# A two-layer attention and expert kernel: the first layer's projections and keys by halves of the sequence, keys placed by ScalarE, and the second layer's first scores split by pieces of the keys

### What is the reference?

```python
x = L0_attn_x                                  # (8, 512, 128) float32, one sequence a core
xn = _layernorm(x)
s = _L0_attn_ref(xn, Wq, Wk, Wv, Wo)           # 16 heads of 8, rotary q and k, causal softmax
g = _silu(xn + chosen_expert(xn))              # 8 experts, the one with the highest gate score
x = x + s * g
xn = _layernorm(x)
s = _L1_attn_ref(xn, ..., slopes)              # 16 heads of 8, biases, scores + slope * distance, no mask
g = _silu(_L1_ffn_ref(xn, Wg, W1, W2))         # 8 experts 128 -> 256 -> 128, weighted sum of the top 2
x = x + s * g
```

### What was edited?

The first layer's projections, rotary products, splits into high and low part and selections go by halves of the tokens. The keys are no longer copied to `k_rows` and moved by transfers: ScalarE writes each member's 32 partitions straight from PSUM to `k_heads`, four instructions a group and half; only the second half of the second layer's keys of groups 1 to 3 still goes by four transfers. Group 0's queries are read out by VectorE. `k_heads` is zeroed by ScalarE from a tile of zeros in place of GpSimd, and so are the ones of the second layer's values. The first layer's scores for the first half of the queries wait for the first half of the keys alone. In the second layer the first half's scores are taken by pieces of the keys: a bank holds two query blocks against one half of the keys, each with its own maximum, and VectorE merges the two. The load of `places` is issued ahead of `expert0`, not with the late loads. The nominal load times, ranks and slacks of the scheduler are new, so the order of all engines changes.

```diff
-S_PARTS = ([[[(1, 0), (0, 256)]], [[(3, 0)], [(2, 0)]]], [[[(HALF * t + n, 0)] for n in range(HALF)] for t in HALVES])
+S_PARTS = ([[[(1, 0), (0, 256)]], [[(3, 0)], [(2, 0)]]], [[[(n, HCOLS * n) for n in range(HALF)] for _ in HALVES], [[(HALF + n, 0)] for n in range(HALF)]])
+def sel_reader(n, g):
+    return DVE if n == "q" and g == 0 else ACT_E
+def placed_at_once(l, n, g, t):
+    return n == "k" and (l == 0 or t == 0 or g == 0)
+def by_piece(l, t):
+    return l == 1 and t == 0
+def key_pieces(l, t):
+    return HALVES[:t + 1] if l == 0 else HALVES
...
-WARM_GAP = 0.344
+WARM_GAP = 0.305
...
+    "places": (("places", SEQ),),
     "expert0": (("expert0", E * D),),
-    "places": (("places", SEQ),),
...
-LATE = ("places", "w1", "w2")
+LATE = ("w1", "w2")
...
                 if kind == "kz":
-                    g, t = step[2:]
...
+                    moved = [g for g in range(GROUPS) if not placed_at_once(1, "k", g, t)]
...
                     for m in range(MEMBERS):
                         rows = slice(ROWS * m, ROWS * m + ROWS)
-                        sp.dma_start(k_heads[rows, g, m, c].bitcast(F32), k_rows[rows, g, c].bitcast(F32)).then_inc(k_moved[l, g, t], 16)
+                        sp.dma_start(k_heads[rows, moved[0]:, m, c].bitcast(F32), k_rows[rows, moved[0]:].bitcast(F32)).then_inc(k_moved, 16)
...
                 elif kind == "proj":
-                    for h in HALVES if l == 0 else (t,):
-                        pe.wait_ge(*W.emptied(("xnT", l, h)))
+                    pe.wait_ge(*W.emptied(("xnT", l, t)))
...
                 elif kind == "s":
-                    pe.wait_ge(*W.emptied(("sel", l, "q", g, t if l else 0)))
-                    for piece in PIECES[l]:
-                        pe.wait_ge(k_moved[l, g, piece], 16 * MEMBERS)
+                    pe.wait_ge(*W.emptied(("sel", l, "q", g, t)))
+                    for piece in (i,) if by_piece(l, t) else key_pieces(l, t):
+                        if placed_at_once(l, "k", g, piece):
+                            pe.wait_ge(*W.emptied(("sel", l, "k", g, piece)))
+                        else:
+                            pe.wait_ge(k_moved, 16 * MEMBERS)
                     W.take(pe, step)
                     for qb, c in S_PARTS[l][t][i]:
-                        n = keys_of(l, qb)
-                        mm = pe.matmul(bank[:, c:c + n], q_rows[:, g, P * qb:P * qb + P], k_heads[:, g, m, 0:n],
+                        keys = cols_of(i) if by_piece(l, t) else slice(0, keys_of(l, qb))
+                        mm = pe.matmul(bank[:, c:c + keys.stop - keys.start], q_rows[:, g, P * qb:P * qb + P], k_heads[:, g, m, keys],
                                        start=True, stop=True)
...
                 elif kind == "sel":      # ScalarE
...
+                            for m in range(MEMBERS):
+                                rows = slice(ROWS * m, ROWS * m + ROWS)
+                                ins = nc.scalar.activation(k_heads[rows, g, m, c], W.bank(step)[rows, c], ACT.Identity,
+                                                           bias=col["minus_rows"][rows])
...
+                elif kind == "zero":
+                    nc.scalar.copy(k_heads[:, g, 2 * i:2 * i + 2, :], warm_in[:].unsqueeze(1).to_broadcast([P, 2, SEQ])).then_inc(heads_zeroed.sem, 1)
...
+                    if by_piece(l, t):   # VectorE, step "s"
+                        ins = dve.tensor_reduce(piece_max[:, i, g, :, m], W.bank(step)[:].rearrange("p (k n) -> p k n", k=HALF),
+                                                AX.X, ALU.max)
...
+                elif kind == "mx":
+                    dve.tensor_tensor(row_max[:, g, b], piece_max[:, 0, g], piece_max[:, 1, g], ALU.max).then_inc(max_merged.sem, 1)
...
-                if kind == "zero":       # GpSimd
-                    nc.gpsimd.memset(k_heads[:, step[2]].bitcast(F32), 0.0).then_inc(heads_zeroed.sem, 1)
```

More of the change, by code:

```diff
@@ L94 @@
 SWITCH, RELOAD, DRAIN = 0.1, 0.105, 0.17
-LOADED = {"x0": 3.2, "x1": 3.4, "qk": 4.8, "rope": 6.8, "rows": 7.8, "gatev": 8.1, "expert0": 12.0, "second": 10.1,
-          "places": 34.0, "w1": 38.0, "w2": 42.0}
+LOADED = {"x0": 3.9, "x1": 4.2, "qk": 5.2, "rope": 7.9, "rows": 9.0, "gatev": 10.3, "second": 12.0, "places": 13.0,
+          "expert0": 14.0, "w1": 45.0, "w2": 50.0}
 XE_FROM = 0.475
@@ L100 @@
 SHARE_OP = 12
-WARM_GAP = 0.344
+WARM_GAP = 0.305
 WARM_COLUMNS = 384
 WARM_FROM, WARM_PRODUCT, COLD_PRODUCT = 1.2, 0.163, 0.3
-SLACK = {PE: 0.004, ACT_E: 0.0, DVE: 0.042, POOL: 0.017, SP: 0.0}
-STICK = 0.0
+SLACK = {PE: 0.035, ACT_E: 0.131, DVE: 0.0, POOL: 0.338, SP: 0.0}
+STICK = 0
 RANK = {
[5 rows of a table removed]
-    "slopes": 62.96, "gating": (-23.4, 33.24), "tail": (91.19, 47.8), "reader": (-53.45, -34.53), "piece": 57.22,
-    "kz": (28.3, 61.84), "zero": 25.41, "ones": (-26.74, 104.82),
[5 rows of a table added]
+    "hid": -9.08, "slopes": 140.65, "gating": (-121.4, 57.24), "tail": (69.36, 214.99),
+    "reader": (-102.41, -15.87), "piece": 99.62, "kz": 108.04, "early": -32.71, "later": 30.36, "zero": 92.5,
+    "ones": (-185.95, 185.3),
 }
@@ L129, in work @@
     for g in range(GROUPS):
-        add(("zero", 0, g), RANK["zero"] + g, [], (POOL, 1.85))
+        for i in range(2):
+            add(("zero", 0, g, i), RANK["zero"] + 2 * g + i, [], (ACT_E, 1.03))
     for l in LAYERS:
-        add(("ones", l), RANK["ones"][l], [], (POOL, 1.85))
+        add(("ones", l), RANK["ones"][l], [], (POOL, 1.85) if l == 0 else (ACT_E, 1.85))
         b, soon = RANK["layer"] * l, RANK["reader"][l]
@@ L138, in work @@
             add(("xnT", l, t), r, [(("xn", l, t), DVE)], (PE, 0.22), (ACT_E, 0.373))
[L139 to L142, removed]
+        for t in HALVES:
+            piece = RANK["piece"] * t if l else RANK["later"] * t
+            turned = [(("xnT", l, t), ACT_E)] + (["second"] if l else [])
             for i, n in enumerate("qk"):
@@ L157, in work @@
                     add(("lo", l, n, t), r + 0.8 + RANK["lo"][l], [(("hi", l, n, t), ACT_E)], (DVE, 0.42))
+        for t in PIECES[l]:
+            piece = RANK["piece"] * t
+            wide = 1.0 if l == 0 else 0.5
+            turned = [(("xnT", l, h), ACT_E) for h in (HALVES if l == 0 else (t,))] + (["second"] if l else [])
             add(("gate", l, t), b + piece + RANK["gate"][l], turned + ["gatev"], (PE, 0.85 * wide), (DVE, 0.19), reader=b + piece + soon)
@@ L193, in work @@
             add(("v", l, t), b + piece + RANK["v"][l], turned + ["gatev"], (PE, 0.85 * wide), (ACT_E, 0.16 + 0.427 * wide), reader=b + piece + soon)
-            todo[("v", l, t), ACT_E][1].append((("ones", l), POOL))
+            todo[("v", l, t), ACT_E][1].append((("ones", l), ACT_E if l else POOL))
+        for t in HALVES:
+            piece = RANK["piece"] * t if l else RANK["later"] * t
             for g in range(GROUPS):
                 for n in "qk":
-                    r = b + (piece + RANK["chain"][l] + 2 if g == 0 else MEMBERS * g + RANK["sel"][l])
-                    reader = DVE if n == "k" and g == 0 else ACT_E
+                    r = b + (piece + RANK["chain"][l] + 2 if g == 0 else MEMBERS * g + RANK["sel"][l] + (0 if l else piece))
+                    reader, split = sel_reader(n, g), placed_at_once(l, n, g, t)
+                    each = (0.33 if reader == DVE else 0.16 if (l, n) == (0, "q") else 0.26) + 0.214
@@ L210, in work @@
-        before = {"s": None, "st": None, "pv": None}
+                        (PE, 0.32 if (l, n) == (1, "k") else 0.215),
+                        (reader, each + (MEMBERS - 1) * (each - OVERLAP[reader]) if split else each), reader=r + soon)
+                    needs = todo[("sel", l, n, g, t), reader][1]
+                    if split:
+                        needs += [(("st", 0, g, 1, i, m), PE) for i in range(len(T_PARTS[0][1])) for m in range(MEMBERS)] if l else \
+                                 [(("zero", 0, g, i), ACT_E) for i in range(2)]
+                    elif n == "q" and l == 1:
+                        needs.append((("mT", 0, g, t), DVE))
@@ new lines, in work @@
+            if l == 1:
+                if t:
+                    add(("kz", 1, t), b + piece + RANK["kz"],
+                        [(("sel", 1, "k", g, t), sel_reader("k", g)) for g in range(GROUPS) if not placed_at_once(1, "k", g, t)]
+                        + [(("st", 0, g, 1, i, m), PE) for g in range(GROUPS) for i in range(len(T_PARTS[0][1])) for m in range(MEMBERS)],
+                        (SP, 0.7 * MEMBERS), (QUEUE, 2.3))
+        before = {"s0": None, "s1": None, "st": None, "pv": None}
@@ L217, in work, with rows_for @@
         for n, (t, g) in enumerate(sequence):
-            pieces = PIECES[l]
-            rows = [(("sel", l, "q", g, t if l else 0), ACT_E)] + [(("kz", l, g, piece), QUEUE) for piece in pieces]
+            pieces = key_pieces(l, t)
+            def rows_for(i):
+                keys = (i,) if by_piece(l, t) else pieces
```

(73 more changed lines are left out.)

68 lines of the change are left out of this document (33 added, 35 removed), and 10 rows, old and new, of the table RANK.

### What did one profiled run look like?

One profiled execution on the slowest core, in us unless ns is written; L12 is line 12 of the kernel. 1 busy time (PEld: TensorE's weight loads), 2 busy tenths in 40 slices (PEclk: granted clock), 3 DMA queues, 4 the chain that ended last, 5 costly groups with the idle time before them and its releaser, 6 DMA issues.

```text
span 194.1 us, 3959 instructions; the slowest of 8 cores (187.0 to 194.1 us)
## 1 busy us (share of the span) xinstructions
PE 167.4 (86%) x1245; PEld 124.3 (64%) x1245; DVE 119.1 (61%) x347; ACT 93.6 (48%) x212; POOL 54.3 (28%) x92
## 2 busy tenths in 40 slices
PE   7419995958299999999998698499999999999993
PEld 3114764845157786776576587488598688779751
DVE  7872929960668997645473496279489569620031
ACT  3001570642104585787085237245597379379520
POOL 8970000449463302420153135500030000000011
PEclk9975999999969999999999999879999999999998
DMA  6840033399920000000146146200000000000000
GB/s 122 278 147 0 0 93 88 57 185 281 331 113 3 3 2 0 3 0 10 43 102 169 40 118 106 73 0 3 2 3 0 3 0 2 30 0 0 3 0 27
DMA packets 7699, 11.85 MB, mean 61 GB/s; under 512 B 1384, under 2 KB 5112, under 8 KB 7424
## 3 DMA queue, kind: packets, MB, share of 16 engines
q1 hardware_dynamic: 7536, 11.47, 22.5%
q10 hardware_dynamic: 144, 0.13, 0.2%
HBM read 9.20 MB, written 0.29 MB: 49 GB/s over the span
## 4 chain that ended last, share of the span: by engine, by line
PE 60%; DMA 12%; SPq 12%; DVE 9%; issue 3%; ACT 1%; POOL 1%; DVEq 0%; ACTq 0%; POOLq 0%
PE bank L714 11%; PE bank L730 11%; PE bank L748 11%; SPq L625 8%; PE bank L807 6%; PE bank L798 5%; DMA k_heads<-k_rows 5%; DMA x_mid<-in_places 5%; SPq L636 4%; PE bank L669 3%; PE bank L790 3%; DVE xn L997 3%; PE warm_ps L661 2%; DMA expert_rows<-ohT 2%; PE bank L757 2%
## 5 line engine op out<-in xcount | busy, mean ns | idle before, releaser
L874 ACT ACTIVATE probs<-bank 128x512 f32<-128x512 f32 (+1 forms) x112 | 55.7, 571 | 35.9 <-PE bank L730 27.3
L714 PE MATMUL bank<-k_heads,q_rows 128*128 128x512 f32 (+3 forms) x128 | 48.1, 436 | 6.6 <-DMA k_heads<-k_rows 4.9
L1073 DVE TENSOR_REDUCE row_max<-bank 128x1 f32<-128x512 f32 x64 | 40.1, 682 | 12.7 <-PE bank L714 12.6
L730 PE MATMUL bank<-q_maxed,k_heads 128*128 128x256 f32 x224 | 41.4, 300 | 3.8 <-DVE xn L1088 3.8
L730 PEld LDWEIGHTS bank<-q_maxed,k_heads 128*128 128x128 f32 x224 | 34.1, 189 | 8.3 <-issue 5.9
L1070 DVE CUSTOM_DVE_ANT_0 bank<-bank,in_second_s 128x256 f32<-128x256 f32 (+2 forms) x64 | 29.6, 519 | 7.1 <-PE bank L714 7.0
L714 PEld LDWEIGHTS bank<-k_heads,q_rows 128*128 128x128 f32 x128 | 23.1, 197 | 12.5 <-issue 10.6
L748 PE MATMUL bank<-probs,v_ext 128*32 128x256 f32 (+1 forms) x448 | 25.3, 367 | 0.3 <-ACT probs L874 0.2
L1150 POOL CAST max_part<-row_max 128x8 fp32r<-128x8 f32 x16 | 3.2, 198 | 78.8 <-DVE row_max L1073 46.0
L1167 POOL TENSOR_TENSOR spread<-xnT,spread 128x256 f32<-128x256 f32 (+1 forms) x24 | 21.4, 911 | 13.0 <-DMA spread<-expert_rows 12.9
L661 PE MATMUL warm_ps<-warm_in 128*128 128x384 bf16 x85 | 19.5, 364 | 1.3 <-DVE warm_in L918 1.3
(11 more groups left out here) (119 smaller groups left out, 189.2 us busy)
## 6 DMA issues: line engine op xcount, KB each, us to landing
spread<-expert_rows SPq DMA_DIRECT2D x8, 256.0 KB, 7.5
in_w_s<-in_w SPq DMA_DIRECT2D x2, 1024.0 KB, 14.1
spread<-expert_rows SPq DMA_DIRECT2D x16, 128.0 KB, 4.5
k_heads<-k_rows SPq DMA_DIRECT2D x16, 64.0 KB, 2.0
k_heads<-k_rows SPq DMA_DIRECT2D x32, 32.0 KB, 3.5
in_second_s<-in_second SPq DMA_DIRECT2D x1, 645.5 KB, 8.9
in_rope_s<-in_rope SPq DMA_DIRECT2D x1, 512.0 KB, 6.8
in_expert_s<-in_expert SPq DMA_DIRECT2D x1, 512.0 KB, 9.6
```

The lines of the kernel that those rows point to most:

```text
L714: mm = pe.matmul(bank[:, c:c + n], q_rows[:, g, P * qb:P * qb + P], k_heads[:, g, m, 0:n], start=True, stop=True)
L730: mm = pe.matmul(bank[:, c:c + queries(t, q0)], k_heads[:, g, m, P * kb:P * kb + P], q_maxed[:, g, q0:HCOLS * (t + 1)], start=True, stop=True)
L874: nc.scalar.activation(probs_of(l, g, t)[:, i, m, 0:n], W.bank(step)[:, 0:n], ACT.Exp, scale=1.0 / SQRT_DK)\
L1073: ins = dve.tensor_reduce(most, scores, AX.X, ALU.max)
```

### What were the times without the change?

| what | value |
|---|---|
| time, median of 2 (range) | 196.49 us (196.32 to 196.66) |
| the profiled execution: its own time, span of the slowest core | 195.78 us, 194.1 us |
| TensorE matmul busy | 167.4 us, 86% of the span |
| of that, `warm` products (L661) | 19.5 us |
| TensorE busy in 0 to 20 us, and of it `warm` | 12.1 us, 6.5 us |
| TensorE busy in 40 to 60 us | 13.5 us |
| granted clock in 15 to 20 us, in 20 to 25 us | 0.61, 1.00 |
| VectorE, ScalarE, GpSimd busy | 119.1, 93.6, 54.3 us |
| GpSimd busy in 5 to 10 us | 4.8 us |
| scores L714, L730: matmuls, mean of one | 128 of 436 ns, 224 of 300 ns |
| ScalarE copy of 128x256 out of PSUM (L883) | 380 ns |
| transfers of keys to `k_heads`: 16 of 64 KB, 32 of 32 KB | 2.0 us, 3.5 us to landing |

### What was expected?

It took TensorE to bound the kernel where it has real work, with the change acting on stretches without any. The sum 196.5 - 7 - 4 - 7 + 3 = 181.5 us was put at 181, range 173 to 189 us in 8 of 10.

### Faster or slower?

New time over old: 0.943, so faster.

The change takes 0.943 of the time before (95% interval 0.937 to 0.949): against the 196.29 us median of before that is 185.2 us, 11.1 us less. The undisturbed executions of the kernel after took 183.94 to 185.7 us; the plain median of all its 13 executions, 198.33 us, is no measure of it, because in 7 of them two or four cores ran at a mean granted clock of 0.84 and took about 196.5 us each.

What follows compares the result with a forecast made beforehand.

Steps and rivals of the forecast that it cites:

- The stretches that it named: Three stretches where TensorE has no real work: kernel start, VectorE's idling until 49.9 us, the gap between the two layers.
- The start: Up to the first scores: clearing on ScalarE, half-width steps and keys from PSUM bring them some 9 us sooner, counted 7.
- the wait for places: First layer: VectorE idles 4.8 us until 49.9 us; loading places earlier removes this, counted as 4 us.
- 1 us for ScalarE: A cost against the gains: ScalarE's added copies, placed ahead of exponentials, may delay them by 1 us.
- ScalarE's new work, 27 us: Some 44 more copies, 17 us at 0.38, and about 10 us of clearing; mostly hidden since ScalarE is 48% busy.
- Between the layers: Gap between layers: scores by pieces fill part of the waits and warm products, most key transfers go; 7 us gained.
- 2 us for the narrower products: A cost: 32 score products of 512 columns become 64 of 256, about 2 us more.

### Why was the prediction right, and where its steps were off?

The main cause of the 11.1 us, as measured, has two parts of about equal size. Clearing `k_heads` on ScalarE and loading `places` early, put into the old kernel alone, gave 0.968 of its time (0.956 to 0.980), 6.2 us. Taking the second layer's first scores by pieces while the first layer still runs gave the other part: with it taken out of the new kernel it took 0.972 of the old time (0.963 to 0.981) instead of 0.943 (0.937 to 0.949), and 5.7 us of the 11.1 were gone. The other edits (the first layer by halves, keys placed by ScalarE, nearly no transfers of keys, a new order) showed no gain of their own. The new kernel without the pieces has them all, with the clearing and the load, and took 0.972 of the old time, where clearing and load alone took 0.968. By the median core of the profiled execution it is slower, 188.8 against 185.1 us, and by the same measure the pieces are then worth 7.3 us (181.5 us with them). Whether the pieces would give as much on top of clearing and load alone, without the other edits, was not run.

The forecast was 181 us, with 173 to 189, and 185.2 us came out. The stretches that it named are the right ones, and its sum was too large by 4 us. Part of the agreement is luck: split at the end of the first layer, it counted 10 us ahead of that point and 5 us behind it, and by the median core 3.1 and 8.2 us came out. The first part was too large, the second too small, and in the sum they partly cancel.

**The start, counted as 7 us, and the wait for places, counted as 4 us.** Together these should have been 11 us, less 1 us for ScalarE. At the end of the first layer's first half of tokens the new kernel is 7.0 us ahead (71.8 against 78.8 us, medians of eight cores). That is the term that was mis-sized, for two reasons.

First, the reason for the slow start was read rightly, but the work was moved onto a path. A normalization of 128x128 took 5.26 us at most before and 0.34 us later in the same run, and the last of the four ended when GpSimd's last memset had ended. The Trainium skill (SBUF — State Buffer, "SBUF: two separate sides") says that a GpSimd operation and a VectorE operation in a 2-port mode take one shared pair of ports for a whole instruction and that the other blocks meanwhile; this trace agrees, with 6.01 us for four normalizations beside the memsets and 1.31 us without. But on ScalarE the same clearing runs until 10.4 us, and the copies of the transposed activations, whose products were ready by 7 us, wait for it (both fences from the kernel after):

```profile
2.72 7.67 ACT L911 CAST k_heads<-warm_in 128x1024 fp32r<-128x1024 bf16 x8
10.29 0.63 ACT L860 COPY xnT<-bank 128x256 f32<-128x256 f32 x2
```

```profile
10.80 5.38 PE L708 MATMUL bank<-xnT,in_qk_s 128*128 128x256 f32 x16 [3.72 <-ACT xnT L860]
```

The 3.72 us in brackets are TensorE's wait. The forecast had added up ScalarE's new work, 27 us, and called it mostly hidden because the engine was only 48% busy. Its busy time grew by 30.2 us (93.6 to 123.8 us), and the share is an average over the span: in the kernel after ScalarE is busy without a gap from 5 to 10 us. Second, a placed key costs more than was counted: 466 ns for a write of 32x256 with a bias, and 380 ns (a plain copy of 128x256) was used. In 20 to 40 us ScalarE's groups read, before (first fence) and after:

```profile
L849 ACT ACTIVATE k_rows<-bank,in_rows_s 128x512 fp32r<-128x512 f32 x3 | 1.9, 694 | 0.0
```

```profile
L904 ACT ACTIVATE k_heads<-bank,in_rows_s 32x256 fp32r<-32x256 f32 x29 | 13.5, 466 | 0.4
```

ScalarE is busy for 18.7 of these 20 us, against 9.6 before. The Trainium skill (ScalarE: Activation LUTs, "What ACT_TABLE_LOAD costs") gives, for a tile of 128 partitions, 280 ns and 0.833 ns an element for an activation with a bias from memory, and says that neighbours overlap by 93 ns; an estimate from that page is 493 ns alone and 400 ns in a row. The trace has 466 ns and, in a row of twelve that took 5.75 us, 479 ns each: nothing overlaps here, and the measurement decides. Activations of the same width on all 128 partitions, also with a bias, do overlap. Four of them, in the old kernel with clearing and load moved, took 1.57 us, 0.37 us from one to the next; four key writes of the kernel after (second fence) took 1.90 us:

```profile
81.97 1.57 ACT L859 ACTIVATE q_rows<-bank,slope_col 128x256 fp32r<-128x256 f32 x4 [0.20 <-ACT o_sb L887]
```

```profile
80.20 1.90 ACT L904 ACTIVATE k_heads<-bank,in_rows_s 32x256 fp32r<-32x256 f32 x4 [0.21 <-PE bank L742]
```

The result is that the old kernel with only the clearing and the load moved reaches the end of the first half at 71.9 us, the same as the full change, though its first scores are 3.3 us later. When three groups of keys went by transfers again in the new kernel, that point came at 69.3 us.

The wait for `places` showed only in part where it was counted: the early load alone moved the end of the first layer's two halves by 1.7 and 1.8 us, where VectorE had idled for 4.8. At the end of the span it was 3.5 us by the median core of five executions, so the 4 us counted were nearly right in size; why half of them shows only behind the first layer stays open.

**Between the layers, 7 us, and 2 us for the narrower products.** Net 5 us; from the end of the first half of the first layer to the end of the span the new kernel gained 4.3 us (109.7 against 114.0 us by the median core). The size comes out near, the picture is right only in part. The forecast expected the warm products in the gap to be used up. They stayed, 4.5 us in 90 to 100 us against 5.2. The first layer's second half even comes to its end only 3.1 us ahead of before, having been 7.0 us ahead. The early scores are not the cause: without them that point comes only 0.4 us sooner (89.6 us), while the old kernel with clearing and load moved has it at 86.2 us. What the trace shows is ScalarE, on which key writes of the second layer stand ahead of a copy that the first layer's last steps need: without the pieces that copy ends 3.3 us later than in the old kernel with clearing and load moved (88.4 against 85.1 us), and TensorE waits 1.55 us for it. How much of the 3.4 us that explains was not isolated. The stretch from there on is then 8.2 us shorter. The forecast gave a part of its 7 us to the missing transfers of keys (18 us of issuing, 4.9 us of TensorE's waits). They alone showed no gain: the new kernel without the pieces issues 2.6 us of them too and needs 99.3 us for this stretch, the old one with clearing and load moved 98.9. Five kernels that take no score early, three in the old order and two in new ones, need 98.9 to 100.7 us for it, a sixth (the early load alone) 97.9 us, and the change 91.5 us. What is saved goes by the first step of the second layer's attention: 32 row maxima of 0.68 us on VectorE, of which 16 are done within 8 us of the end of the first layer, where without it none is done for 19.5 us.

**What stays open.** Each kernel with a part taken out was ordered anew by the same scheduler, with ranks tuned for the full change. The run with keys by transfers shows how much that alone can do: it lost 22 us in a stretch where its work is the same, with the early scores kept. So 5.7 us for the early pieces hold for this pair of orders; the second test, which keeps the split and only makes it wait, got 193.6 us from yet another order, which makes a mere accident of order unlikely but doesn't exclude a part of it. The 2 us for narrower products were not isolated; the kernel with the pieces made to wait is 1.2 us slower by the median core than the one without pieces. Whether a better order would let the 2.5 us that transfers win in the first half live on wasn't tried, and neither was the change with the old ranks.

### What carries over to other kernels?

Before moving work to an engine that is idle on average, look at that engine in the windows where the work will land: here 7.7 us of clearing stood ahead of a 0.6 us copy on which everything waited, and an engine at 48% was at 93% where its new 13.5 us went. Where two layers follow each other, splitting the later one's first step by the part of its input that is ready early gave about as much (5.7 us) as both repairs in the first layer (6.2 us). And in a kernel whose order comes from a tuned list, compare marks inside the trace and not only end times: here an edit won 2.5 us where it acts and lost 22 us where it doesn't.

### What did the runs show of the hardware?

The granted clock was part of the price of each wait. Before, it was 0.71 and 0.61 in 10 to 20 us, with TensorE busy for only 1.95 us in 5 to 10 us and 1.36 us in 10 to 15 us, and the first eight projections took 5.5 us. The levels are 1.2 and 2.4 GHz, so both windows are mixtures. With the clearing moved, the same eight projections took 3.67 us on one core, at a granted clock of 1.00 in 10 to 15 us; with both edits they took 5.37 us on another core, at 0.69 in the same window. In the kernel after, a core at a mean clock of 1.00 took 179.5 us and one at 0.954 took 184.0 us, with the same instructions. The median core went from 0.945 to 0.981 by the change; how much of the 11.1 us that is was not isolated, since no run changes the clock alone. It is not the whole: without the pieces the median core of the four executions ran at 0.989 and was still 7 us slower than the change.

ScalarE's writes of 32 partitions at four different offsets did not overlap (479 ns from one to the next at 466 ns each), while activations of the same width on 128 partitions did (0.37 us from one to the next at 0.47 us each).
